# First layer norm of a graph attention and expert network: order of loads, engines of three operations, place of six small matmuls

**Profile.** One profiled execution on the slowest core, in us unless ns is written; L12 is line 12 of the kernel. 1 busy time (PEld: TensorE's weight loads), 2 busy tenths in 40 slices (PEclk: granted clock), 3 DMA queues, 4 the chain that ended last, 5 costly groups with the idle time before them and its releaser, 6 DMA issues.

```text
span 808.0 us, 12870 instructions
## 1 busy us (share of the span) xinstructions
PE 778.6 (96%) x3993; PEld 672.6 (83%) x3994; DVE 578.8 (72%) x923; ACT 444.7 (55%) x685; POOL 173.8 (22%) x217
## 2 busy tenths in 40 slices
PE   3999999989999998699999999999999999999998
PEld 3997899989999886499988888888888888888886
DVE  6866744667887856985443956999999984798367
ACT  4532433356666633433344746888888784687430
POOL 4565454301100000006010100111122110011043
PEclk9999999999999999799999999999999999999999
DMA  6543344414532142328763986999999996799147
GB/s 245 186 131 124 112 131 131 151 62 157 183 134 76 57 147 86 123 86 311 264 234 115 336 329 206 376 410 404 403 410 400 402 411 264 239 395 364 66 148 268
DMA packets 52118, 183.34 MB, mean 227 GB/s; under 512 B 8092, under 2 KB 8364, under 8 KB 51908
## 3 DMA queue, kind: packets, MB, share of 16 engines
q1 hardware_dynamic: 41364, 146.52, 49.7%
q0 software_dynamic: 10720, 36.38, 12.1%
HBM read 168.60 MB, written 20.03 MB: 233 GB/s over the span
## 4 chain that ended last, share of the span: by engine, by line
PE 90%; DVE 5%; DMA 2%; POOL 1%; issue 1%; ACT 1%; POOLq 0%; SPq 0%; DVEq 0%; ACTq 0%
PE bank L1154 28%; PE bank L1155 27%; PE bank L1156 27%; PE bank L1388 2%; PE bank L1257 2%; PE bank L1246 2%; PE bank L1428 1%; DMA raw<-y_dram,row_i 1%; DMA res<-x 1%; PE bank L1161 1%; DVE res L1140 1%; DVE ring L754 1%; DVE stats L774 0%; POOL raw_more L501 0%; DVE res L952 0%
## 5 line engine op out<-in xcount | busy, mean ns | idle before, releaser
L754 DVE TENSOR_TENSOR ring<-raw_more,ring 128x1024 fp32r<-128x1024 f32 x132 | 152.9, 1219 | 8.2 <-ACT ring L694 8.2
L1154 PE MATMUL bank<-ring,xgT 128*128 128x512 f32 x320 | 131.4, 411 | 0.0
L694 ACT ACTIVATE ring<-raw_more 128x1024 fp32r<-128x1024 f32 x124 | 124.7, 1060 | 5.4 <-PE bank L1156 5.1
L1155 PE MATMUL bank<-ring,xgT 128*128 128x512 f32 x320 | 126.7, 396 | 0.0
L1156 PE MATMUL bank<-ring,xgT 128*128 128x512 f32 x320 | 126.4, 395 | 0.0
L1154 PE MATMUL bank<-ring,ring_tail 128*128 128x384 f32 x352 | 120.7, 343 | 0.5 <-DVE dup_junk L834 0.3
L1156 PE MATMUL bank<-ring,ring_tail 128*128 128x384 f32 x352 | 117.9, 335 | 0.0
L1155 PE MATMUL bank<-ring,ring_tail 128*128 128x384 f32 x352 | 117.8, 335 | 0.0
L754 DVE TENSOR_TENSOR ring<-raw,ring 128x1024 fp32r<-128x1024 f32 x84 | 99.2, 1221 | 9.8 <-ACT ring L694 6.2
L754 DVE TENSOR_TENSOR ring_tail<-raw,ring_tail 128x1024 fp32r<-128x1024 f32 x56 | 72.7, 1306 | 19.3 <-ACT ring_tail L514 19.3
L514 ACT ACTIVATE ring_tail<-raw 128x1024 fp32r<-128x1024 f32 x56 | 58.5, 1054 | 29.1 <-PE bank L1156 27.0
(11 more groups left out here) (211 smaller groups left out, 1414.6 us busy)
## 6 DMA issues: line engine op xcount, KB each, us to landing
raw<-weights SPq DMA_DIRECT2D x140, 512.0 KB, 4.5
raw_more<-weights SPq DMA_DIRECT2D x132, 512.0 KB, 5.8
y_dram<-y_sb POOLq DMA_DIRECT2D x20, 512.0 KB, 7.0
y_dram<-x POOLq DMA_DIRECT2D x11, 512.0 KB, 3.8
res<-x SPq DMA_DIRECT2D x3, 512.0 KB, 4.2
xn_dram<-rows POOLq DMA_DIRECT2D x3, 512.0 KB, 2.9
out<-res SPq DMA_DIRECT2D x6, 256.0 KB, 4.1
mask_dram<-edge_w,edge_at POOLq DMA_INDIRECT x48
```

The costliest lines, as they stand in the source:

```text
L694: a.activation(hi(dst + k), raw_of(r), ACT.Copy).then_inc(hi_done, 1)
L754: return v.tensor_tensor(dst, src, f32(high), ALU.subtract)
L1154: mm(ps, l_hi, r_hi, start=start, stop=False)
L1155: mm(ps, l_hi, r_lo, start=False, stop=False)
```

**Timings so far.**

| | before |
|---|---|
| median of 3 runs | 808.83 us (807.77 to 810.13) |
| profiled execution, its own time | 809.54 us |
| its span in the profile | 808.0 us |
| TensorE busy (matmul) | 778.6 us, 96% of the span |
| VectorE / ScalarE / GpSimd busy | 578.8 / 444.7 / 173.8 us |
| chain that ended last | TensorE 90%, VectorE 5%, DMA 2%, the rest 1% each or less |
| granted TensorE clock, mean | 0.994 |

**Computes.**

```python
def _layernorm(x, eps=1e-05):
    m, v = jnp.mean(x, -1, keepdims=True), jnp.var(x, -1, keepdims=True)
    return (x - m) / jnp.sqrt(v + eps)

h = _layernorm(x)                         # 384 x 1024: three token tiles
q, k, v = h @ wq.T + bq, h @ wk.T + bk, h @ wv.T + bv
q2, k2, v2 = q @ wiq.T + biq, k @ wik.T + bik, v @ wiv.T + biv   # 16 heads
mask[src, dst] = softplus(edge_type_weights)[edge_type - 1]      # 6144 edges
x = x + softmax(q2 @ k2.T * scale + mask) @ v2 @ wo.T + bo
x = x + ffn(_layernorm(x))                # 16 experts, top 4, and a shared one
```

**Modification.** SyncE waits for token tile 0 before it issues anything beyond the three token tiles, and the first weight piece is issued ahead of the edge lists. The normed rows of tile 2 are made by ScalarE (scale and bias per row) instead of VectorE, which for that writes one more small value, minus mean times inverse deviation, ahead of its rows. ScalarE splits the first weight piece ahead of those rows, and casts the edge rows behind the transposes' evictions. The remainder of the first piece is made by GpSimd instead of VectorE. All six pair-number matmuls stand behind the first piece of the projection. The waits on `xn_done` count one less from then on.

```diff
--- before.py
+++ after.py
@@ -207,6 +207,7 @@
         c_set, consts = sem("c_set"), sem("consts")
         v_step = sem("v_step")
         ln_var, ln_sd, xn_done = sem("ln_var"), sem("ln_sd"), sem("xn_done")
+        first_y, last_xn = sem("first_y"), sem("last_xn")
         xT_done, xT_hi, xT_lo = sem("xT_done"), sem("xT_hi"), sem("xT_lo")
         gate_hi, gate_lo = sem("gate_hi"), sem("gate_lo")
         sp_ready, sp_exp, sp_ln = sem("sp_ready"), sem("sp_exp"), sem("sp_ln")
@@ -325,9 +326,10 @@
         def _(sp):
             for t in range(T):
                 sp.dma_start(res[:, t, :], x[t * P:(t + 1) * P, :]).then_inc(x_in[t], 16)
+            sp.wait_ge(x_in[0], 16)
+            sp.dma_start(raw[:, 0, :], weights[0]).then_inc(raw_in[0], 16)
             sp.dma_start(ecol_i[:], edge_cols).then_inc(edge_in, 16)
             sp.dma_start(erow_i[:], edge_rows).then_inc(edge_in, 16)
-            sp.dma_start(raw[:, 0, :], weights[0]).then_inc(raw_in[0], 16)
             sp.dma_start(bias[:], biases).then_inc(small_in, 16)
             sp.dma_start(w_in[:, 0, :], etw.partition_broadcast(P).rearrange("p a n -> p (a n)")).then_inc(small_in, 16)
             for p in range(1, RAWS):
@@ -393,6 +395,8 @@
             affine(lower[:], [[1, EXPERTS + 1], [-1, EXPERTS]], ALU.is_gt, 0.0, 0, 0)
             pool.wait_ge(c_set, n_set[0])
             g.memset(dup_junk[:, 0, 0:1], 0.0).then_inc(consts, 1)
+            pool.wait_ge(hi_done, 1)
+            g.tensor_tensor(lo(0), raw_of(0), f32(hi(0)), ALU.subtract).then_inc(lo_done, 1)
             put(g.memset(mask[:], ABSENT))
 
 
@@ -430,7 +434,8 @@
             pool.dma_start(mask[:], mask_dram.rearrange("(t p n) a -> p t (n a)", t=T, p=P)).then_inc(mask_in, 16)
 
             pool.wait_ge(small_in, 80)
-            pool.wait_ge(xn_done, T)
+            pool.wait_ge(xn_done, T - 1)
+            pool.wait_ge(last_xn, 1)
             for t in range(T):
                 pool.wait_ge(proj_done, C + t)
                 g.tensor_tensor(res[:, t, :], res[:, t, :], bo_b[:], ALU.add).then_inc(res_bo, 1)
@@ -452,7 +457,7 @@
                 r = slice(64 * half, 64 * half + 64)
                 pool.dma_start(token_table.rearrange("(p c) a -> p (c a)", p=P)[r], zero_i[r]).then_inc(y_free, 16)
             for t in range(T):
-                pool.wait_ge(xn_done, T + t + 1)
+                pool.wait_ge(xn_done, T + t)
                 pool.dma_start(xn2_dram[t * P:(t + 1) * P, :], rows[:, t, :]).then_inc(xn2_stored, 16)
             pool.wait_ge(route_done, 1)
             pool.wait_ge(y_fill, 16 * (MAX_BLOCKS - EXPERTS))
@@ -530,11 +535,14 @@
             act.wait_ge(ln_var, T)
             act.wait_ge(c_set, 1)
             a.activation(sd[:], mv[:, :, 1], ACT.Sqrt, bias=eps_c[:, 0:1]).then_inc(ln_sd, 1)
+            split(0)
+            act.wait_ge(first_y, 1)
+            a.activation(rows[:, T - 1, :], res[:, T - 1, :], ACT.Identity, scale=ln_s[:, 3, T - 1:T],
+                         bias=ln_s[:, 1, T - 1:T]).then_inc(last_xn, 1)
+            for n in range(2 * T):
+                xT_split(n, xnT)
             act.wait_ge(edge_in, 32)
             a.activation(erow[:], erow_i[:], ACT.Copy).then_inc(erow_done, 1)
-            split(0)
-            for n in range(2 * T):
-                xT_split(n, xnT)
             for p in range(1, RAWS):
                 split(p)
             act.wait_ge(small_in, 80)
@@ -801,12 +809,14 @@
             dve.wait_ge(ln_var, T)
             dve.wait_ge(ln_sd, 1)
             newton(mv[:, :, 1], sd[:], ln_s[:])
-            for t in range(T):
+            v.scalar_tensor_tensor(out=ln_s[:, 1, T - 1:T], in0=mv[:, T - 1, 0:1], scalar=-1.0, in1=ln_s[:, 3, T - 1:T],
+                                   op0=ALU.mult, op1=ALU.mult).then_inc(first_y, 1)
+            for t in range(T - 1):
                 v.tensor_scalar(rows[:, t, :], res[:, t, :], mv[:, t, 0:1], ln_s[:, 3, t:t + 1], ALU.subtract,
                                 ALU.mult).then_inc(xn_done, 1)
-            split(0)
             for n in range(2 * T):
                 xT_split(n, xnT)
+            dve.wait_ge(lo_done, 1)
             for p in range(1, RAWS):
                 split(p)
 
@@ -955,7 +965,7 @@
 
             def add_rows(t):
 
-                dve.wait_ge(xn_done, T + t + 1)
+                dve.wait_ge(xn_done, T + t)
                 v.tensor_tensor(res[:, t, :], res[:, t, :], rows[:, t, :], ALU.add)
 
             second_norm(0)
@@ -1177,17 +1187,18 @@
 
             pe.wait_ge(consts, 1)
             for t in range(T):
-                pe.wait_ge(xn_done, t + 1)
+                if t < T - 1:
+                    pe.wait_ge(xn_done, t + 1)
+                else:
+                    pe.wait_ge(last_xn, 1)
                 for half in range(2):
                     xT(t, half)
-            pe.wait_ge(erow_done, 1)
-            for group in range(5):
-                pe.wait_ge(xT_lo, group + 1)
-                pid_rows(group)
             pe.wait_ge(xT_lo, 2 * T)
             for i in range(C):
                 if i == 1:
-                    pid_rows(5)
+                    pe.wait_ge(erow_done, 1)
+                    for group in range(EG // 2):
+                        pid_rows(group)
                 if i >= 2:
                     pe.wait_ge(proj_lo, i - 1)
                 project(P_V + i, bank[6 + i % 2], xnT).then_inc(proj_done, 1)
@@ -1362,7 +1373,7 @@
 
 
             def xT2(t):
-                pe.wait_ge(xn_done, T + t + 1)
+                pe.wait_ge(xn_done, T + t)
                 for half in range(2):
                     xT(T + t, half)
```

**After the run.** Run time went up by 0.61%.

The changed kernel takes 814.07 us (median of 4 runs, 813.15 to 814.62) where the kernel before takes 808.45 beside it: ratio 1.0061, 95% interval [1.0049, 1.0073]. Timed once more it took 813.29 against 809.15: ratio 1.0041 [1.0027, 1.0054]. It is slower, by 4.1 to 5.6 us, and the forecast was no change.

The account below looks back on a forecast made before the run. TensorE, busy 96% of the span, was taken to bound the kernel. Earlier tile -1.5, added small VectorE step +0.2 and pair-number matmuls +1.1 sum to -0.2 us: 808.6 us, no change, range 807.0 to 810.2.

Parts of the forecast that it names:

- moving the remainder to GpSimd only clears an engine that was not last: First norm: GpSimd's first remainder takes about 2.4 us, with over 4 us until needed, and only clears a non-last engine.
- A disturbance of VectorE's row writes: First norm: GpSimd's 128x1024 operation disturbs VectorE, the 1.3 us are not won, 811.5 us; chance of slower 0.08.
- The gain from the earlier tile: Kernel start: other loads held back, tile 2 there by 7.2; statistics, root and Newton steps move 1.5 us forward.
- The bill for the pair-number matmuls: Behind the first projection piece: five matmuls, free before, cost their full time there and add some 1.1 us.
- TensorE sets the end: Nearly everywhere: TensorE is busy 96% of the span; only its projection start and work added behind it count.

**Why the forecast of no change was wrong.**

**The main cause: GpSimd's operation held VectorE on the path that starts the kernel.** The forecast was 808.6 us; the kernel took 814.07, and 813.29 when timed again. GpSimd's subtraction of the first weight remainder reads two SBUF tensors for 2.34 us. VectorE's new one-column operation, also with two SBUF inputs, began 0.08 us behind it and took 2.27 us instead of 0.16; then GpSimd's fill of the mask held VectorE's first normed rows, so that two took 2.32 us instead of 1.53. Together that is 2.1 + 0.8 = 2.9 us in front of the first transpose. With nothing but a wait added, which started the same GpSimd operation behind VectorE's rows, the first transpose came at 11.87 us instead of 14.86 and the kernel took 809.99 us (ratio 1.0010 to the kernel before, where the change has 1.0061 and, timed again, 1.0041). With that work back on VectorE it took 809.84 us. The cleanest pair are two kernels on one chip, both with five pair-number matmuls ahead of the first projection, that differ in that wait alone: 811.33 us without it and 808.88 with it. With the fill put ahead of the subtraction the two rows fell back to 1.52 us. So this cause holds 0.3 to 0.5% of the time, 2.5 to 4.4 us of the 4.1 to 5.6.

The Trainium skill states it in SBUF — State Buffer, section Who interferes with whom: a VectorE instruction with two SBUF inputs contends with a GpSimd instruction that reads SBUF, not with one that only writes it, and a 2-port mode of VectorE contends with GpSimd as such; who comes second is fully blocked. The traces agree in three cases: 2.27 us beside the subtraction; 0.16 beside the fill; 0.69, unchanged, for an eviction with one input from PSUM. A fourth fits: the rows, a `tensor_scalar` in float32, lost about 0.8 us beside the fill. That they ran in a 2-port mode is an inference, as no trace here names the mode; undisturbed they took 0.76 us each, where a two-input operation of their size takes 1.22.

**The step of the prediction that failed** was the sentence that moving the remainder to GpSimd only clears an engine that was not last. In the sum of the forecast the move stood at nothing; the runs show 2.9 us in its place, ahead of the first transpose. It priced GpSimd's operation by its own length (2.4 us; it took 2.34) and by the slack of its result (4 us; it had that), but not by what ran on VectorE in those 2.4 us. A disturbance of VectorE's row writes was named as the way to slower, at 811.5 us, inside the 8% given to that side. Its size, too, was set too low, and its place was another: a hold of 2.1 us on the small step ahead of the rows, then 0.8 us on the rows. The trace of before had the evidence, beside the very row that gave the 2.4 us. Its timeline, around 143 us:

```profile
141.32 1.23 DVE L754 TENSOR_TENSOR ring_tail<-raw,ring_tail 128x1024 fp32r<-128x1024 f32 x1 [0.33 <-ACT ring_tail L514]
...
145.48 5.89 DVE L754 TENSOR_TENSOR ring_tail<-raw,ring_tail 128x1024 fp32r<-128x1024 f32 x1 [0.33 <-ACT ring_tail L514]
```

and GpSimd's part of it:

```profile
143.15 7.12 POOL L436 TENSOR_TENSOR res<-res,bo_b 128x1024 f32<-128x1024 f32 x3
```

A VectorE operation of two SBUF inputs that takes 1.23 us took 5.89 beside GpSimd's three additions, and ended 1.1 us behind the last of them. The prediction took the GpSimd duration and did not look at what VectorE did in that stretch.

**The gain from the earlier tile was set too large.** Holding back the other loads was to bring tile 2's statistics forward by 1.5 us, to 7.2. They began at 7.94, 0.75 us sooner than before: VectorE still waited 0.62 us for the tile. In the seven traces with the loads held back the statistics begin between 7.74 and 8.08 us. What it was worth is seen where GpSimd starts later: VectorE's rows begin at 10.92 instead of 11.67. No run changed the loads alone, and none changed alone which engine makes the third tile's rows, so neither has a time of its own.

**The bill for the pair-number matmuls was right.** Forecast was 1.1 us for five matmuls that had been free and now stand where TensorE has no gap. From the first to the second projection the changed kernel takes 5.78 us (20.94 to 26.72) where the one before took 4.69 (19.21 to 23.90), 1.09 more. With GpSimd's start moved in both, putting the five back ahead of the first projection took the time from 809.99 to 808.88 us.

**That TensorE sets the end was right.** The second projection began 2.8 us late (26.72 us against 23.90), and the changed kernel stayed that far behind until past 127 us. Another 0.5 us arose near 150 us, where GpSimd's additions held a VectorE operation for 6.35 us instead of 5.89 and TensorE then waited 0.21 us for VectorE at 155 us, where the kernel before has no wait. Its timeline there:

```profile
148.28 6.35 DVE L762 TENSOR_TENSOR ring_tail<-raw,ring_tail 128x1024 fp32r<-128x1024 f32 x1 [0.33 <-ACT ring_tail L519]
```

The last 0.3 us of the 3.6 arose between 325 and 416 us; their cause was not followed.

**What stays open.** The two timings of the change lie 0.2% apart, and the first (5.6 us between the medians) is 2 us more than the profiled spans differ. Part of that is further time at the lower level of the granted clock: in the trace that has it 3.4 us from 182.9 us on, which cost that execution 1.5 us. By a mean clock of 0.992 instead of 0.994, five of nine executions of the change had it, and 8 of 42 of the kernel before. A late start alone does not seem to bring it: the two kernels that kept the hold on VectorE, one with the pair-number matmuls ahead and one with the fill ahead, had it in 2 of 17. Whether the change makes it more frequent or it was chance is not settled.

**What to carry to other kernels.**

Before work goes to GpSimd, list what VectorE runs in the same microseconds: a reading GpSimd operation of 2.3 us turned a 0.16 us step with two SBUF inputs into 2.27 us, and it mattered because this small step stood at the head of the chain. Look for a pair of the two engines that already overlap in the trace; a duration that is a multiple of its sisters' (5.89 against 1.23 us) is the mark. A later start can be the whole cure: here one wait brought the first projection 2.8 us forward. And a small matmul is free only where the engine was waiting anyway: five of them behind the first projection's first piece cost 1.1 us; count the gap it leaves as well as the one it goes to.

**What the runs showed of the hardware that was not expected.**

TensorE's transposes change pace within a run of 24: from 0.21 us each to 0.11. In the kernel before all but the last ran at 0.21 (5.17 us in all); in the changed one the last nine ran at 0.11 (4.35 us). The profile's rows show a granted clock of 1.00 for both, but the trace has no clock record ahead of 17.47 us in the kernel before and of 18.02 us in the changed one, and these are the moments at which the pace doubles. So the 1.00 of earlier rows has no reading behind it. All eight traces fit this. The switch came at different times, at 18.06 us in one trace of the changed kernel and at 19.08 in another of the same kernel, though the transposes began at 14.86 and 14.82, so a start that is 1 us sooner need not end 1 us sooner: with the fill moved, the first transpose came 0.94 us sooner and the first projection 0.7. In TensorE: Matmul & The Clock Gate, Part 1, the Trainium skill tells of a start at the cold level of 1.2 GHz and a warm one of 2.4, at a point that varies from run to run; the factor of two in the pace agrees.

The fill of the mask, a GpSimd operation that reads nothing, held the VectorE operation that reads one tensor and two values per row (two of them took 2.32 us instead of 1.53) but not the small ones with two tensor inputs (0.16 us).

A hold shows as a long duration of the held operation, not as idle time, and its length goes by what is left of GpSimd's work and not by the size of the held operation: a 128x1 operation was held for 2.1 us, and a 128x1024 one, held through what was left of three additions, took 5.89.
